# Another order of TensorE's work in the steps of an attention recommender

**Trace summary.** The page is one execution under the profiler, slowest core; times in us unless marked ns, Lnnn a source line. Parts: engine busy times, 40 slices in busy tenths (PEclk is TensorE's granted clock), DMA queues, the critical chain, the costliest instruction groups (busy, mean ns, idle before and its releaser), DMA issues.

```text
span 1205.4 us, 64885 instructions
## 1 busy us (share of the span) xinstructions
PE 1155.0 (96%) x28475; PEld 1058.2 (88%) x28475; DVE 901.3 (75%) x1693; ACT 888.5 (74%) x1459; POOL 389.9 (32%) x424
## 2 busy tenths in 40 slices
PE   5689999999999999999999999999999999999986
PEld 5688899999999999999999999999999999999974
DVE  2368778778877777887877788787778778778864
ACT  2567777777787777778778777877877777787743
POOL 6422333432332343243234324323333432341000
PEclk9899999999999999999999999999999999999987
DMA  3111211221121121112112111211211221121110
GB/s 81 50 49 51 63 46 48 59 55 45 52 61 42 50 61 51 49 52 59 44 50 61 48 51 53 59 42 51 61 46 51 56 57 44 52 60 40 32 24 10
DMA packets 42687, 60.67 MB, mean 50 GB/s; under 512 B 18432, under 2 KB 20120, under 8 KB 42652
## 3 DMA queue, kind: packets, MB, share of 16 engines
q1 hardware_dynamic: 30364, 34.96, 11.4%
q0 software_dynamic: 12288, 25.19, 7.9%
HBM read 26.53 MB, written 0.01 MB: 22 GB/s over the span
## 4 chain that ended last, share of the span: by engine, by line
PE 95%; DVE 2%; issue 1%; ACT 1%; DMA 0%; SPq 0%; ACTq 0%
PE keys_ps L464 36%; PE values_ps L484 20%; PE scores_ps L419 15%; PE out_ps L395 12%; PE out_ps L499 4%; PE values_ps L444 3%; PE values_ps L456 2%; PE out_ps L437 2%; DMA b_sb<-in_L_rec_b_dram 0%; DVE low L810 0%; PE keys_ps L551 0%; DVE centred L785 0%; DVE row_max L780 0%; DVE probsT L829 0%; DVE probs L822 0%
## 5 line engine op out<-in xcount | busy, mean ns | idle before, releaser
L351 POOL DMA_INDIRECT rows<-in_L_rec_emb_table_dram,ids_now x384 | 368.8, 960 | 655.7 <-PE out_ps L499 556.6
L675 ACT COPY keys<-keys_ps 128x768 f32<-128x768 f32 x384 | 307.6, 801 | 134.1 <-PE keys_ps L464 133.9
L484 PE MATMUL values_ps<-wv_sb,input 128*128 128x128 f32 x2048 | 277.7, 279 | 1.5 <-ACT values L647 1.4
L484 PEld LDWEIGHTS values_ps<-wv_sb,input 128*128 128x128 f32 x2048 | 262.1, 192 | 12.6 <-ACT values L647 12.5
L464 PE MATMUL keys_ps<-high,mT_high 128*128 128x384 f32 x768 | 230.7, 382 | 13.4 <-DVE low L810 13.4
L780 DVE TENSOR_REDUCE row_max<-scores_ps 128x16 f32<-128x384 f32 x192 | 106.6, 555 | 182.8 <-PE scores_ps L419 182.8
L464 PE MATMUL keys_ps<-high,mT_low 128*128 128x384 f32 x768 | 200.0, 342 | 0.0
L464 PE MATMUL keys_ps<-low,mT_high 128*128 128x384 f32 x768 | 199.6, 342 | 0.0
L419 PE MATMUL scores_ps<-keys,input 128*32 128x48 f32 x12288 | 187.0, 208 | 6.6 <-ACT keys L675 0.6
L419 PEld LDWEIGHTS scores_ps<-keys,input 128*32 128x32 f32 x12288 | 158.0, 109 | 33.8 <-issue 18.9
L810 DVE TENSOR_TENSOR low<-input,high 128x768 fp32r<-128x768 f32 x192 | 178.5, 930 | 3.4 <-ACT high L638 3.4
(11 more groups left out here) (90 smaller groups left out, 900.3 us busy)
## 6 DMA issues: line engine op xcount, KB each, us to landing
blocks<-probsT SPq DMA_DIRECT2D x512, 64.0 KB
rows<-in_L_rec_emb_table_dram,ids_now POOLq DMA_INDIRECT x384
w_sb<-in_L_rec_W_dram SPq DMA_DIRECT2D x1, 384.0 KB
x_int<-in_r_x_dram SPq DMA_DIRECT2D x1, 192.0 KB, 2.7
wq_sb<-in_L_rec_Wq_dram SPq DMA_DIRECT2D x1, 192.0 KB
wk_sb<-in_L_rec_Wk_dram SPq DMA_DIRECT2D x1, 192.0 KB
wv_sb<-in_L_rec_Wv_dram SPq DMA_DIRECT2D x1, 192.0 KB
cst<-consts_dram SPq DMA_DIRECT2D x1, 145.5 KB, 2.5
```

The costliest lines, as they stand in the source:

```text
L351: nc.gpsimd.indirect_dma_start(out=rows[:, s * GPS + k, :], out_offset=None, in_=emb_table, in_offset=bass.IndirectOffsetOnAxis(ap=ids_now ...
L484: last = nc.tensor.matmul(values_ps[:, (jt % TV) * E:(jt % TV + 1) * E], inputs[lay][:, p, jt * QB:(jt + 1) * QB, :].rearrange("p b f -> p ...
L675: copied = nc.scalar.copy(keys[:, h, :, :].rearrange("p b f -> p (b f)").rearrange("p (c n) -> p c n", c=2), keys_ps[:, h, :, 0:HALF])
```

**Starting point.**

| | before |
|---|---|
| time, median of 3 runs (lowest to highest) | 1208.46 us (1205.82 to 1212.12) |
| time of the profiled execution | 1207.24 us |
| its span | 1205.4 us |
| TensorE matmuls busy | 1155.0 us (96%) |
| TensorE weight loads busy | 1058.2 us (88%) |
| VectorE busy | 901.3 us (75%) |
| ScalarE busy | 888.5 us (74%) |
| GpSimd busy | 389.9 us (32%) |
| TensorE matmuls busy between 300 and 600 us, between 600 and 900 us | 298.20 us, 298.13 us |
| granted clock in these two stretches | 1.00 |
| out products of two second-layer steps (k = 4, then k = 1) start at | 601.98 us, 619.94 us |
| scores after these two steps start at | 608.29 us, 626.28 us |
| weight loads of the second half of the values in the first-layer step between | 1.03 us from 613.93 us |
| transposes of gathered rows in the last-layer step between start at | 617.04 us |

**Computes.**

```python
e = emb_table[ids]                      # 2048 x 24 x 128
att = e
for l in range(3):
    Q, K, V = (att @ W[l] for W in (Wq, Wk, Wv))    # each split into 2 heads
    scores = einsum('bfhd,bghd->bhfg', Q, K)
    probs = softmax(scores)
    att = einsum('bhfg,bghd->bfhd', probs, V) + att
att_out = att.reshape(B, F * E) @ final_w
h = relu(e.reshape(B, F * E) @ W1 + b1)
h = relu(h @ W2 + b2)
return sigmoid(att_out + sigmoid(h @ W3 + b3))
```

**Change tried.** On TensorE, second-layer steps ran out products, scores, keys of head 0, values part 0, keys of head 1, values part 1; they now run out products, values part 0, scores, keys of both heads, values part 1. Last-layer steps issue the residual products ahead of the scores instead of behind them. ScalarE copies values part 0 ahead of the keys of head 0 in second-layer steps, with the exponentials still between the copies of the two heads, and copies the residual ahead of the next step's high part. VectorE adds the out products and makes the next low part ahead of the score's maximum in second-layer steps, and makes the low part ahead of the normalization in last-layer steps. `PAGE_FILL`, which sets the number of filler instructions ahead of TensorE's loop, goes from 186 to 177.

```diff
-    PAGE_FILL = 186
+    PAGE_FILL = 177
...
+            def residual_products(i, k):
+
                 lay, p = at(k)
                 by_quad = inputs[lay][:, p, :, 0:F].rearrange("p (j q) f -> p q j f", q=QB)
...
                 last.then_inc(residual_done, 1)
+
+            def mark_products(i, k):
...
 # TensorE, values_product
-                elif k == NP - 1:
-                    pe.wait_ge(dnn_copied, times(i, 2, 2))
-                elif k % L == 1:
+                else:
+
+                    if isinstance(i, int) and lay:
+                        pe.wait_ge(att_done[lay - 1], count(i, k))
+                    elif isinstance(i, int):
+                        pe.wait_ge(e_copied, times(i, 2, p + 1))
+
                     i0, k0 = back(i, k, 1)
-                    if there(i0, k0):
+                    earlier = full_before(i, k)
+                    if k == NP - 1:
+                        pe.wait_ge(dnn_copied, times(i, 2, 2))
+                    elif k % L == 1 and there(i0, k0):
                         pe.wait_ge(marks_copied, count(i0, k0))
...
 # TensorE, step
+                first = k % L == 1 and not late
                 if k % L and there(i3, k3) and not late:
                     out_ready(i3, k3)
-                if k % L == 1 and there(i3, k3):
+                if first and there(i3, k3):
                     out_product(i3, k3)
+                if first and there(i, k):
+                    values_product(i, k, 0)
                 if lay == LASTL and there(i, k):
                     residual_ready(i, k)
+                    residual_products(i, k)
                 if there(i1, k1):
                     scores(i1, k1)
...
                     keys_product(i, k, 0)
-                    if lay != LASTL and not late:
+                if there(i, k):
+                    if k % L == 2 and not late:
                         values_product(i, k, 0)
                     keys_product(i, k, 1)
...
 # ScalarE, step
+                if lay == LASTL and there(i, k):
+                    copy_residual(i, k)
                 if there(i2, k2):
                     high_part(i2, k2)
-                if lay == LASTL and there(i, k):
-                    copy_residual(i, k)
...
-                if k % L == 1 and there(i, k):
+                first = k % L == 1 and there(i, k) and not late
+
+                if first:
+                    copy_values(i, k, 0)
                     copy_keys(i, k, 0)
                 if there(i1, k1):
                     exponentials(i1, k1)
...
-                if k % L != 1 and there(i, k):
+                if there(i, k) and not first:
                     copy_keys(i, k, 0)
+                if k % L == 2 and there(i, k) and not late:
+                    copy_values(i, k, 0)
                 if there(i, k):
-                    if lay != LASTL:
-                        copy_values(i, k, 0)
                     copy_keys(i, k, 1)
...
 # VectorE, step
+                if k % L == 1 and there(i3, k3):
+                    add_out(i3, k3)
+                if k % L == 1 and there(i2, k2):
+                    low_part(i2, k2)
                 if there(i1, k1):
                     centre(i1, k1)
-                if at(k3)[0] != LASTL and there(i3, k3):
+                if k % L == 0 and there(i2, k2):
+                    low_part(i2, k2)
+                if k % L == 2 and there(i3, k3):
                     add_out(i3, k3)
...
-                if there(i2, k2):
+                if k % L == 2 and there(i2, k2):
                     low_part(i2, k2)
```

More of the change, by code:

```diff
@@ L367, in _, with operands_ready @@
         def _(pe):
-            def out_ready(i, k):
+            def operands_ready(i, k):
                 lay, p = at(k)
@@ L372, in out_ready @@
                 pe.wait_ge(values_copied[lay], count(i, k))
+            def out_ready(i, k):
+                operands_ready(i, k)
                 earlier = full_before(i, k)
@@ L430, in residual_ready @@
                 pe.wait_ge(att_done[at(done[1])[0]], count(*done))
-            def mark_products(i, k):
+            def residual_products(i, k):
                 lay, p = at(k)
@@ L439, in mark_products @@
                 last.then_inc(residual_done, 1)
+            def mark_products(i, k):
+                lay, p = at(k)
+                by_quad = inputs[lay][:, p, :, 0:F].rearrange("p (j q) f -> p q j f", q=QB)
                 earlier = full_before(i, k)
@@ L472, in values_product @@
                     pe.wait_ge(values_half[lay], count(i, k))
-                elif k == NP - 1:
-                    pe.wait_ge(dnn_copied, times(i, 2, 2))
-                elif k % L == 1:
+                else:
[3 more added lines that the diff above has]
+                        pe.wait_ge(e_copied, times(i, 2, p + 1))
                     i0, k0 = back(i, k, 1)
-                    if there(i0, k0):
+                    earlier = full_before(i, k)
+                    if k == NP - 1:
+                        pe.wait_ge(dnn_copied, times(i, 2, 2))
+                    elif k % L == 1 and there(i0, k0):
                         pe.wait_ge(marks_copied, count(i0, k0))
-                else:
-                    earlier = full_before(i, k)
-                    if earlier:
+                    elif earlier:
                         pe.wait_ge(values_copied[at(earlier[1])[0]], count(*earlier))
@@ L533, in step @@
                         out_product(i3, k3)
-                    if late:
+                    if late and lay != LASTL:
                         values_product(i, k, 0)
@@ L707, in step @@
                 i2, k2 = next_step(i, k)
+                late = isinstance(i, int) and i == 0
                 if there(i1, k1) and at(k1)[0] != LASTL:
                     copy_values(i1, k1, 1)
+                if lay == LASTL and there(i, k):
+                    copy_residual(i, k)
                 if there(i2, k2):
                     high_part(i2, k2)
-                if lay == LASTL and there(i, k):
-                    copy_residual(i, k)
                 if k == NP - 1 and there(i, k):
@@ L729, in step @@
                     copy_rows(i, s, n)
-                if k % L != 1 and there(i, k):
+                if there(i, k) and not first:
                     copy_keys(i, k, 0)
+                if k % L == 2 and there(i, k) and not late:
+                    copy_values(i, k, 0)
                 if there(i, k):
-                    if lay != LASTL:
-                        copy_values(i, k, 0)
                     copy_keys(i, k, 1)
+                if late and lay != LASTL and there(i, k):
+                    copy_values(i, k, 0)
             for lay in range(L):
```

**After the run.** Run time stayed within half a per cent, down by 0.35%.

| | before | after |
|---|---|---|
| time, median of 20 runs (lowest to highest) | 1208.68 us (1205.82 to 1212.12) | 1204.61 us (1202.79 to 1208.14) |
| time over time before | 1 | 0.9965, 95% interval 0.9956 to 0.9974 |
| profiled execution, its span | 1207.24 us, 1205.4 us | 1203.72 us, 1201.9 us |
| GpSimd busy | 389.9 us | 425.6 us |

The change makes the kernel faster by 0.35%, 4 us, where 13 us were forecast.

A forecast was written before the change was run, and what follows sets the result against it. TensorE's instruction stream was taken to bound the kernel. 64 last-layer steps at 0.2 us gave 13 us off 1208.5 us, with second-layer steps about unchanged: 1195 us, range 1184 to 1210 us.

The forecast's parts named there:

- TensorE's stream sets the end, and only stalls in it can be won: Whole kernel: TensorE is busy over 99% of the time between 120 and 900 us, so only its stalls can be won.
- the residual products fill the gap ahead of the last-layer scores: Last-layer steps, 64: residual products need no keys and fill a gap of about 0.25 us; 0.2 us a step counted.
- The 0.1 us hoped for at the transposes of gathered rows: Last-layer steps: with the residual copied earlier, transposes that its copy held at times may start up to 0.1 us sooner.
- the second-layer step keeps its length, since the wait moves and is not won: Second-layer steps, 64: the values' 0.18 us stall goes, the scores wait for keys instead; the step stays about 6.3 us.
- ScalarE's chain of keys copy, exponentials and keys copy could overshoot: Second-layer steps: overshoots the values by 0.4 us more than the old stall; without last-layer gain, 1221 us; slower 0.13.
- VectorE's new order costs nothing: Second-layer steps: summing outputs and making the low part first costs nothing, since softmax results are wanted three steps later.

**Why the prediction was right or wrong.**

The forecast was 1195 us, faster by 13 us, and the kernel became faster by 4 us (1208.68 to 1204.61 us), inside the range of 1184 to 1210 us.

**The main cause.** The last-layer steps win 0.16 us each by filling a wait with the residual products, and the second-layer steps lose 0.20 us each by their new order, so that almost nothing is left: a loop turn went from 35.264 to 35.211 us, which is 1.7 us in 32 turns. The other 2 us of the 4 lie outside the loop's steady part, and most of them go with a higher granted clock there: 0.92 against 0.88 between 40 and 80 us in the profiled executions. In single runs with the same average clock, 0.986, the kernel before took 1206.23 us and the changed one 1205.99 us. With the last-layer part alone the kernel took 1199.19 us, with the second-layer part alone (VectorE's new order in it) 1225.22 us, against 1208.52 us for the kernel before on the same chip.

**That TensorE's stream sets the end, and only stalls in it can be won.** The first half held: every shift of the time in the loop was found in TensorE's loads. The second half did not: the stream also has costs between unlike pieces, which no row lists as a wait.

**That the residual products fill the gap ahead of the last-layer scores, about 0.2 us a step.** Right in its mechanism, a little too large: 0.16 us, 10 us in 64 steps, and 9.3 us were measured with this part alone. The 0.1 us hoped for at the transposes of gathered rows did not come; they still start 0.30 us behind the loads ahead of them, so the residual's copy, which the profile before named in half of these waits, was not what held them.

**That the second-layer step keeps its length, since the wait moves and is not won. This is the step that failed.** The wait did move as forecast: the second half of the values no longer waits for the copy of the first (-0.19 us) and the scores wait for the second head's keys instead (+0.20 us). But the step did not keep its length, it became 0.20 us longer, 13 us in 64 steps, because the forecast priced the moved pieces as if they cost the same anywhere. Before, the first half of the values stood between the keys of both heads, which use weights of the same shape, 128 x 128, and took 0.954 us. Now it stands between the out products (64 x 64) and the scores (128 x 32) and takes 1.088 us, 0.13 us more; the keys of both heads in a row take 0.06 us more than they did apart, without the wait. With the 0.01 us that the moved wait grew by, that is the 0.20 us. Putting this half next to the keys again, behind the scores, with the gathers of embedding rows left out of both kernels for all groups but the first, shortened the loop turn from 34.606 to 34.253 us and the kernel from 1186.37 to 1179.95 us. The Trainium skill, page TensorEngine Tiling (Array Packing), section Tiling Modes, Key Properties, says that a change of tiling mode, unlike a change of tile within a mode, drains TensorE. The traces agree with it: eight loads of the values take 0.888 or 0.954 us with a piece of the same shape behind them and 1.088 us with another shape, and 64 loads of scores take 0.67 us ahead of the dense products (same shape, 128 x 32) and 0.82 us ahead of keys or out products. What stands in front counts as well: behind the residual products, whose matmuls are four times as wide (192 columns, not 48), the scores take 0.80 us though marks of their own shape follow. That the 0.13 us is the drain, and no other effect of the neighbours (keys also have another number format, fp32r, and 384 columns), is that page's reading and was not separated here.

**That ScalarE's chain of keys copy, exponentials and keys copy could overshoot.** It does, to the extent that was thought likely: the second copy was forecast to be 0.1 to 0.3 us late, and the scores that wait for it start 0.20 us late in each step, 0.01 us more than the old wait and not 0.4 us more. Of the 0.20 us, 0.07 us are the exponentials': with them behind both copies the wait shrank by that much, but the kernel took 1233.84 us, because late exponentials made VectorE late, and a first-layer step then waited 0.77 us for its values once a turn.

**That VectorE's new order costs nothing.** No wait of TensorE's on VectorE shows between 400 and 1100 us, before or after. It was not run by itself.

**What the forecast did not have.** The dense products start 0.135 us earlier once a turn, since the copy of the values ahead of them ends earlier: 4 us in 32 turns, which is why the sum in the loop is not a loss (10 us won, 13 us lost, 4 us won). It did not have the clock at the start and the end either, on which most of what is left of the 4 us hangs. Whether the changed number of filler instructions ahead of the loop (177, not 186) has a part in that was not tested.

**What to carry to other kernels.**

When a tuned stream of TensorE work is put in another order, price each piece by its neighbours: take its length from its first load to the next piece's first load, in a place with the neighbours that it will get. Count the changes between shapes of weights before and after, here 0.13 to 0.14 us each, as carefully as the waits. A change that bundles two independent moves is worth splitting: here one half alone gave 9.3 us and the bundle 4 us. And where a result is as small as 0.3%, compare the granted clocks of the runs before it is put down to the change.

**What the runs showed of the hardware that was not expected.**

- Gathers issued by GpSimd stretch TensorE's scores in mid-stream, with no semaphore between. The scores issued in second-layer steps take 0.82 us in the two kernels that gather only for the first group, and 0.85 to 1.60 us on average in those with them. The excess over 0.82 us, for both such steps of a turn, was 0.61 us before and after the change, 0.51 us with the last-layer part alone, and 1.0 us with the second-layer part alone and with the values behind the scores. It depends on how the gathers fall against the scores. In the changed kernel it costs about 18 us (1204.61 to 1186.37 us). Whether the gathers' transfers do it, or GpSimd's own work for them, was not separated; leaving them out takes away both.
- With the gaps so variable, the time of one kernel cannot judge an order. The values behind the scores looked like a loss of 3 us with the gathers and were a gain of 6 us without them.
- GpSimd's mean time for one gather went from 960 to 1086 ns with the change, though its own program is the same: 60 of the 384 took over 1.5 us, and one did before. It was 1035 ns with the last-layer part alone, and 962 ns with the second-layer part and VectorE's new order alone, so these two do not do it by themselves. Why was not tested.
- Single runs of one kernel differ by how long TensorE is granted 1.2 instead of 2.4 GHz near the start and the end: the kernel before took 1206.28 us in a run with an average granted clock of 0.987 and 1212.44 us in one with 0.982.
